# Spectra laid out in 128-row slots, half as many stores of them, and four-slot load rings in the return stage

## The chip, the cores and the metric

The kernel runs on one core of one Trainium2 chip. The metric is the time of one execution on the device in microseconds (us), the median of several runs. Lower is better.

## The reference

The input `x` is (8, 32, 128, 128), batch by channel by image, float32. Two residual layers follow each other. Layer 0, which the change lies in, cut to what matters:

```python
g = _gn(x)                                        # normalised in groups of 4 columns
x_ft = symmetric_padding(rfftshift(jnp.fft.rfft2(g, norm='forward')), im_shape, im_shape)
out_ft = jnp.einsum('bixy,ioxy->boxy', x_ft, multiplier)    # 32 x 32 channels, one matrix per frequency
x = x + jnp.fft.irfft2(irfftshift(out_ft), s=im_shape, norm='forward')
```

Layer 1 is an attention block of Fourier layers, `x = x + _L1_conv_ref(_gn(x), ...)`. It takes the larger part of the time, and the change leaves it as it is.

## The kernel before, in words

Everything is one program, `build`, written engine by engine: each stage is a `Block` in which SyncE, ScalarE (ACT), VectorE (DVE), TensorE (PE) and GpSimd (POOL) have their own instruction streams, and semaphores order them. There is no scheduler; the order in the code is the order on each engine. A stage ends when all engines are through. `wait_ge(*now(s, i, u))` waits for this turn's event, `prev` and `prev2` for that of one and two turns ago (a buffer is free again), `then_inc` reports an event. A DMA adds 16 to its semaphore when it has landed.

Stages, in order: the statistics of the first normalisation; the **spectra stage** (names `s1_`, lines 416 to 583); the **channel mixing** (`s2_`, lines 591 to 768); the **return stage** (`s3_`, lines 771 to 911); then layer 1.

*Spectra stage.* Loop over 32 channels, four per turn (slots `n` 0 to 3). A channel is a tile of 128 image rows by 8 images x 128 columns. SyncE loads it (line 455). TensorE transforms along one axis (L488, 16 matmuls), ScalarE and VectorE copy and scale the result to `rowft` (L523, L559, L564), TensorE transforms along the other (L498, L503), ScalarE copies odd parts to `cross` (L531, L532), VectorE adds and subtracts to `spec` (L576, L578), and POOL mends single rows of it (L476, L477). `spec[n]` holds for each channel 128 partitions (two halves of the batch, 64 frequencies each) by 2 parts `f` (frequency and its mirror) by 2 (`c`, real and imaginary) by 260 floats (4 images x 65 frequencies). `store` (line 441) writes it to the DRAM tensor `xs_d`: SyncE the part f=0, ScalarE f=1, each in 4 DMAs per channel of 64 partitions by 1040 bytes. ScalarE's stores stand in its stream behind the copies for the next channels (`store_minus`, after `odd`), so while it issues them it copies nothing, and they wait for POOL's mending. `spec[n]` is free when its 8 stores have landed, 128 on `stored[n]`.

*Channel mixing.* 16 steps of 8 frequencies along y. Per step and partition a buffer `raw[u]` takes the spectra, 4 slots x 8 images x 65 frequencies, with the partition saying (f, c, input channel). SyncE's `load_x` (lines 619 to 622) fills it with two DMAs, partitions 0 to 63 and 64 to 127. `load_w` (lines 624 to 629) loads the weights of the step in five groups of 13 frequencies, each when TensorE is through with the same group of the step before. ScalarE (partitions 0 to 63) and VectorE (64 to 127) build the matmul operand `mov` from `raw` group by group (`make`, lines 673 to 682, a shared tile), TensorE multiplies (L667), ScalarE copies a part (L691), VectorE folds the results into `res` (L705 to L716), POOL stores them to `ds_d` (L651). The two loads of `raw` are issued behind the fifth weight load of the step before.

*Return stage.* Loop over 32 channels, two per turn. SyncE loads the channel's mixed spectra `sp_in[u]` from `ds_d` (L792) and the channel of the input, `xin[u]` (L800); TensorE transforms back (L818, L830) with ScalarE's copies between (L854); VectorE adds `xin` (L885), ScalarE stores the sum to `x1_d` (L862, `x_d` in the trace) and squares it (L864), VectorE gathers the sums (L890) and the sums of squares (L893) for the next normalisation. Spectrum i+1 is loaded when TensorE is through with the columns of channel i-1, and `xin` of channel i when the add of channel i-2 is done.

## Time and profile before

| | |
|---|---|
| median of 3 runs | 2194.45 us (2192.07 to 2204.52) |
| profiled execution, its own time | 2208.42 us |
| its span, first to last instruction | 2206.7 us |
| mean granted TensorE clock | 0.911 of full speed |
| TensorE busy | 1670.4 us, 76% |
| VectorE busy | 1320.3 us, 60% |
| ScalarE busy | 1073.1 us, 49% |
| POOL busy | 581.1 us, 26% |
| moved by DMA | 384.56 MB in 172710 packets, mean 174 GB/s |

"Busy" is the time in which an engine executes instructions; issuing a DMA and waiting are not in it. The profiled execution is one of its own, so sums of durations are to be set against its 2208.42 us and not against the median. The share of DMA in a stretch is the mean busy share of 16 DMA engines, where a packet counts as busy from its start to its end, however slowly it moves; so share and GB/s are read together. In the rows below a line number is that of the kernel before; POOL, SPq and ACTq are GpSimd and the DMA issues of SyncE and ScalarE.

### The profile page before, as it was taken

To read this page: it belongs to the slowest core of one execution; us is meant where nothing else is said; L and a number is where in the kernel's file an instruction comes from. 1 tells how busy PE (TensorE), PEld (TensorE's weight loads), DVE (VectorE), ACT (ScalarE), POOL (GpSimd) and SP (SyncE) were. 2 spreads that over 40 slices of the span, in tenths; PEclk is the share of its full clock that TensorE was granted. 3 is DMA by queue.
4 is the path that set the end of the run, shared out by engine and by line. 5 is a ranking of instruction groups with operands and counts; after the bars stand their busy time and mean duration, and the time that the engine had idled before them with its cause. 6 is when DMAs were issued, how large, how long until landed. Compare 5 with 4: busy or idle time off the path is not lost. (4 is left out here: it accounts for less than half of the span.)

```text
span 2206.7 us, 104291 instructions
## 1 busy us (share of the span) xinstructions
PE 1670.4 (76%) x43034; PEld 1405.6 (64%) x43034; DVE 1320.3 (60%) x2716; ACT 1073.1 (49%) x2322; POOL 581.1 (26%) x631
## 2 busy tenths in 40 slices
PE   5788244444588499673699999998898799996775
PEld 1687244334488399563466666687686699995665
DVE  3345644435488577798444444464454588884988
ACT  6333344535344266696244444433444355553665
POOL 0255200000000399100344444302010255551110
PEclk9899578787799799897799999999999799997999
DMA  9576699999599488200000000020839333333997
GB/s 381 159 223 212 201 331 315 310 313 303 224 362 365 147 256 247 100 0 0 2 0 0 0 0 0 1 69 29 220 100 251 97 133 133 133 124 134 410 381 303
DMA packets 172710, 384.56 MB, mean 174 GB/s; under 512 B 16224, under 2 KB 102496, under 8 KB 170208
## 3 DMA queue, kind: packets, MB, share of 16 engines
q1 hardware_dynamic: 106080, 274.41, 38.3%
q10 hardware_dynamic: 61952, 92.42, 12.2%
q0 software_dynamic: 4608, 16.78, 1.9%
q8 instruction: 45, 0.74, 0.1%
q14 instruction: 25, 0.20, 0.0%
HBM read 261.52 MB, written 122.03 MB: 174 GB/s over the span
## 5 line engine op out<-in xcount | busy, mean ns | idle before, releaser
L667 PE MATMUL bank<-s_mov,s_w 128*32 128x32 f32 x8320 | 142.2, 241 | 203.3 <-DMA s_w<-in_w 194.8
L1453 DVE COPY s_hx<-bank 128x512 f32<-128x512 f32 x264 | 170.1, 686 | 201.7 <-PE bank L1401 201.7
L667 PEld LDWEIGHTS bank<-s_mov,s_w 128*32 128x32 f32 x8320 | 130.0, 137 | 215.7 <-DMA s_w<-in_w 206.6
L1453 ACT COPY s_hx<-bank 128x512 f32<-128x512 f32 x264 | 141.8, 589 | 196.0 <-PE bank L1401 196.0
L1401 PE MATMUL bank<-s_diag,s_col 32*32 32x256 f32 x8448 | 199.9, 390 | 17.6 <-POOL s_diag L1374 8.1
L1657 PE MATMUL bank<-cst,s_chunk 128*64 128x128 f32 x1536 | 203.9, 291 | 12.0 <-POOL s_chunk L1720 6.4
L1658 PE MATMUL bank<-cst,s_chunk 128*64 128x128 f32 x1536 | 203.9, 291 | 0.0
L1657 PEld LDWEIGHTS bank<-cst,s_chunk 128*64 128x64 f32 x1536 | 189.7, 190 | 21.6 <-POOL s_chunk L1720 6.8
L1658 PEld LDWEIGHTS bank<-cst,s_chunk 128*64 128x64 f32 x1536 | 189.6, 190 | 0.0
L1667 PE MATMUL bank<-cst,s_half 128*128 128x128 f32 x1024 | 128.8, 279 | 41.7 <-ACT s_half L1675 41.7
L1401 PEld LDWEIGHTS bank<-s_diag,s_col 32*32 32x32 f32 x8448 | 111.5, 103 | 74.1 <-issue 48.8
L1667 PEld LDWEIGHTS bank<-cst,s_half 128*128 128x128 f32 x1024 | 119.8, 192 | 49.5 <-ACT s_half L1675 48.9
L1416 PE MATMUL bank<-s_hx,scratch 128*32 128x128 f32 x4224 | 143.5, 277 | 0.5 <-ACT s_flat L1461 0.5
L949 PE MATMUL bank<-cst,s_rowft 128*32 128x66 f32 x8192 | 134.4, 223 | 5.3 <-DVE s_rowft L962 2.8
L949 PEld LDWEIGHTS bank<-cst,s_rowft 128*32 128x32 f32 x8192 | 123.4, 111 | 13.3 <-DVE s_rowft L962 3.0
L1416 PEld LDWEIGHTS bank<-s_hx,scratch 128*32 128x32 f32 x4224 | 107.8, 110 | 36.3 <-issue 28.3
L679 ACT COPY s_mov<-s_raw 64x416 f32<-64x416 f32 x80 | 44.8, 560 | 176.6 <-DMA s_raw<-xs_d 176.5
L1374 POOL TENSOR_TENSOR s_diag<-coef,cst 128x1024 f32<-128x1024 f32 x66 | 127.6, 1933 | 0.0
L1366 POOL TENSOR_TENSOR s_col<-spec_u,img_r 128x128 f32<-128x128 f32 x66 | 30.3, 460 | 359.6 <-PE bank L1401 201.9
L1675 ACT COPY s_half<-bank 128x512 f32<-128x512 f32 x128 | 72.0, 587 | 87.0 <-DVE s_res L2311 61.2
L995 POOL TENSOR_TENSOR s_g<-s_x,gn_scale 128x1024 f32<-128x1024 f32 x32 | 64.5, 2015 | 182.9 <-DMA s_x<-x_d 180.9
L679 DVE COPY s_mov<-s_raw 64x416 f32<-64x416 f32 x80 | 30.0, 375 | 136.9 <-DMA s_raw<-xs_d 134.8
(374 smaller groups left out, 3954.4 us busy)
## 6 DMA issues: line engine op xcount, KB each, us to landing
s_w<-in_w SPq DMA_DIRECT2D x80, 832.0 KB, 18.8
s_x<-in_x SPq DMA_DIRECT2D x96, 512.0 KB, 6.0
s_x<-x_d SPq DMA_DIRECT2D x64, 512.0 KB, 5.2
s_y<-y_d SPq DMA_DIRECT2D x64, 512.0 KB, 4.5
s_raw<-xs_d SPq DMA_DIRECT2D x32, 520.0 KB, 13.7
ds_d<-s_d POOLq DMA_DIRECT2D x32, 512.0 KB, 11.4
s_d<-ds_d SPq DMA_DIRECT2D x32, 512.0 KB, 6.3
x_d<-s_x ACTq DMA_DIRECT2D x32, 512.0 KB, 6.9
```

What stands on the lines that cost most here:

```text
L667: last = nc.tensor.matmul(ps[g][32 * q:32 * q + 32, 32 * jj:32 * jj + 32], wv[:, j, q, :], mcol[:, q, j, :], start=True, stop=True, tile_p ...
L679: copy(mv[p0:p0 + 64, :, f, 0, :, js], rv[u][p0:p0 + 64, :, :, js])
L949: last = nc.tensor.matmul(o[rows, :], rf[:, 4 * h + k, part * N + 32 * q:part * N + 32 * q + 32], K(name), start=(part == 0), stop=(part = ...
L995: nc.gpsimd.tensor_tensor(gv, xin[u][:, :].rearrange("y (m j) -> y m j", j=GRP), gn2_scale[:, :].unsqueeze(2).broadcast_to([P, B * 32, GRP ...
L1374: nc.gpsimd.tensor_tensor(diag[g][:, :].rearrange("p (m k) -> p m k", k=KQ), coef[:, bass.ds(f * 2 * NH, 2 * NH)].unsqueeze(2).broadcast_t ...
L1401: last = nc.tensor.matmul(ps[bank][32 * q:32 * q + 32, 256 * h:256 * h + 256], col[g][rows, c0:c0 + 32], diag[g][rows, 256 * q:256 * q + 256],
L1416: last = nc.tensor.matmul(ps[6][32 * b:32 * b + 32, g * P:(g + 1) * P], probs_t[:, m * 32:(m + 1) * 32], hx[:, m * P:(m + 1) * P], start=( ...
L1453: op(hx5[:, b0:b0 + 2, :, r, :], ps[bank][:, :].rearrange("p (b n c) -> p b n c", b=2, n=8)).then_inc(bank_sb[bank], 1)
L1657: nc.tensor.matmul(bank[0:64, k * N:(k + 1) * N], s, K("inv_re"), start=True, stop=True)
L1658: last = nc.tensor.matmul(bank[64:128, k * N:(k + 1) * N], s, K("inv_im"), start=True, stop=True)
L1667: last = nc.tensor.matmul(bank[:, k * N:(k + 1) * N], half[:, k * N:(k + 1) * N], K("inv_w"), start=True, stop=True)
L1675: nc.scalar.copy(half[:, :], bank[:, :]).then_inc(half_sb[h][u], 1)
```

## The change

In the spectra stage `xs_d` gets another order of axes: it was (f, n, c, channel, q, batch, j) with the frequency along y split into n (16) and q (4), and is (s, f, c, channel, batch, j) with s = 4n + q. `store` writes real and imaginary part in one DMA: 2 DMAs per engine and channel for 4, of 64 partitions by 2 pieces of 1040 bytes. `stored` counts 64 for 128. In the mixing `load_x` fills `raw[u]` with one DMA over 128 partitions, each of 4 pieces of 2080 bytes, where two DMAs had rows of 8320 bytes, and `make` waits for 16 for 32. In the return stage `xin` and `sp_in` have four buffers for two; SyncE issues the loads of the first four channels ahead of its loop, and then spectrum and input of a channel together, when both uses of the slot are done. TensorE and VectorE do the same work with four channels per turn.

```diff
-    xs_d = nc.dram_tensor("xs_d", (2, N // 8, 2, T, 4, B, NF), F32).ap()
+    xs_d = nc.dram_tensor("xs_d", (N // 2, 2, 2, T, B, NF), F32).ap()
...
-            x_in, stored, row_ps = sem("s1_x_in", 4), sem("s1_stored", 4, 128), sem("s1_row_ps", 2, 1)
+            x_in, stored, row_ps = sem("s1_x_in", 4), sem("s1_stored", 4, 64), sem("s1_row_ps", 2, 1)
...
             def store(eng, i, n, f):
                 for par in range(2):
                     p = slice(64 * par, 64 * par + 64)
-                    for c in range(2):
-                        eng.dma_start(xs_d[f, :, c, bass.ds(4 * i + n, 1), :, 4 * par:4 * par + 4, :].rearrange("n o q b j -> n (o q) (b j)"),
-                                      spec[n][p, (2 * f + c) * 2 * ND:(2 * f + c + 1) * 2 * ND]).then_inc(stored[n], 16)
+                    eng.dma_start(xs_d[:, f, :, bass.ds(4 * i + n, 1), 4 * par:4 * par + 4, :].rearrange("s c t b j -> s (t c) (b j)"),
+                                  spec[n][p, f * 4 * ND:(f + 1) * 4 * ND].rearrange("p (c n) -> p c n", c=2)).then_inc(stored[n], 16)
...
-                            dve.wait_ge(stored[n], 128 * i + begins(stored))
+                            dve.wait_ge(stored[n], 64 * i + begins(stored))
...
                     def load_x(n, u):
-                        for f in range(2):
-                            sp.dma_start(raw[u][64 * f:64 * f + 64, :],
-                                         xs_d[f, bass.ds(n, 1), :, :, :, :, :].rearrange("o c t q b j -> (o c t) (q b j)")).then_inc(x_in[u], 16)
+                        sp.dma_start(rv[u].rearrange("p q b j -> p q (b j)"),
+                                     xs_d[bass.ds(4 * n, SLOTS), :, :, :, :, :].rearrange("s f c t b j -> (f c t) s (b j)")).then_inc(x_in[u], 16)
...
-                        eng.wait_ge(*now(x_in, i, u, 32))
+                        eng.wait_ge(*now(x_in, i, u, 16))
...
-            xin = [sb(f"s3_x{u}", CW) for u in range(2)]
-            sp_in = [sb(f"s3_d{u}", CW) for u in range(2)]
+            xin = [sb(f"s3_x{n}", CW) for n in range(4)]
+            sp_in = [sb(f"s3_d{n}", CW) for n in range(4)]
...
-                    load_spectrum(0, 0)
-                    with sp.Fori(0, T // 2 - 1) as i:
-                        turn(i, False)
-                    turn(T // 2 - 1, True)
+                    def load(i, n):
+                        sp.dma_start(sp_in[n][:, :], ds_d[:, bass.ds(4 * i + n, 1), :, :].rearrange("s o b n -> s (o b n)")).then_inc(d_in[n], 16)
+                        sp.dma_start(xin[n][:, :], laid_channel(x, 4 * i + n)).then_inc(x_in[n], 16)
+                    for n in range(4):
+                        load(0, n)
+                    with sp.Fori(1, T // 4) as i:
+                        for n in range(4):
+                            sp.wait_ge(*now(col_ps[1], 2 * i - 2 + n // 2, n % 2))
+                            sp.wait_ge(*now(added[1], 2 * i - 2 + n // 2, n % 2))
+                            load(i, n)
...
-                    def cols(i, u):
-
-                        pe.wait_ge(*now(d_in, i, u, 16))
+                    def cols(i, n):
+                        u = n % 2
+                        pe.wait_ge(d_in[n], 16 * (i + 1))
```

Two places in the order of instructions. The first is ScalarE in the spectra stage, the first turn, from one channel's stores to the next (`s_rowft` is `rowft`, `s_cross` is `cross`). Before:

```order
L445 DMA xs_d<-s_spec 16x4x260 x4
L523 ACTIVATE s_rowft<-bank,gn_scale 128x2x64 x4
L531 ACTIVATE s_cross<-bank 128x130
L532 COPY s_cross<-bank 128x130
L531 ACTIVATE s_cross<-bank 128x130
L532 COPY s_cross<-bank 128x130
L445 DMA xs_d<-s_spec 16x4x260 x4
```

Now:

```order
L444 DMA xs_d<-s_spec 64x2x260 x2
L522 ACTIVATE s_rowft<-bank,gn_scale 128x2x64 x4
L530 ACTIVATE s_cross<-bank 128x130
L531 COPY s_cross<-bank 128x130
L530 ACTIVATE s_cross<-bank 128x130
L531 COPY s_cross<-bank 128x130
L444 DMA xs_d<-s_spec 64x2x260 x2
```

Between the same copies two stores stand where four stood, each of 64 x 2 pieces of 260 floats instead of 16 x 4.

The second is SyncE at the start of the return stage (`s_d` is `sp_in`, `s_x` is `xin`; ISA rows are waits and registers). Before:

```order
L792 DMA s_d<-ds_d 128x1024
L802 UNCONDITIONAL_BRANCH
L802 ISA
L792 ISA
L792 DMA s_d<-ds_d 128x1024
L800 ISA
L800 DMA s_x<-in_x 128x1024
```

Now:

```order
L789 DMA s_d<-ds_d 128x1024
L790 DMA s_x<-in_x 128x1024
L789 DMA s_d<-ds_d 128x1024
L790 DMA s_x<-in_x 128x1024
L793 UNCONDITIONAL_BRANCH
L793 ISA
L789 ISA
```

The rows of now begin at the fifth of eight loads in a row. Before, three loads stood ahead of the first wait that an event of the stage releases; now eight stand ahead of the loop, spectrum and input in turn.

## Rows read from the trace of the kernel before

**Rows 1.** The page, section 2: GB/s moved in each of the 40 slices of 55 us

```profile
GB/s 381 159 223 212 201 331 315 310 313 303 224 362 365 147 256 247 100 0 0 2 0 0 0 0 0 1 69 29 220 100 251 97 133 133 133 124 134 410 381 303
```

**Rows 2.** The page, section 5: the costliest group of the channel mixing

```profile
L667 PE MATMUL bank<-s_mov,s_w 128*32 128x32 f32 x8320 | 142.2, 241 | 203.3 <-DMA s_w<-in_w 194.8
```

**Rows 3.** Stretches of 5 us in the mixing; last columns TensorE clock, DMA share, GB/s

```profile
245.00:250.00 5.00, 0.00 (x0) 0.00 (x0) 4.18 (x10) 0.00 (x0) 0.00 (x0) 0.50 1.00 216
255.00:260.00 5.00, 2.99 (x183) 2.84 (x187) 1.81 (x8) 4.87 (x10) 0.00 (x0) 0.50 1.00 414
315.00:320.00 5.00, 3.22 (x200) 2.88 (x188) 2.90 (x14) 2.05 (x5) 1.07 (x2) 1.00 1.06 221
560.00:565.00 5.00, 4.26 (x257) 3.78 (x252) 4.58 (x19) 4.89 (x11) 0.00 (x0) 0.80 0.17 71
```

**Rows 4.** DMA of the mixing, 250 to 570 us: all packets

```profile
DMA packets 18202, 99.59 MB, mean 311 GB/s; under 512 B 2240, under 2 KB 2240, under 8 KB 16320
```

**Rows 5.** Waits in the spectra stage, 85 to 220 us: total, times, longest

```profile
ACT s_rowft L523 <- issue: 83.2, 29, 4.8
```

**Rows 6.** Timeline of the spectra stage: start us, us, engine, line

```profile
129.58 1.98 PE L488 MATMUL bank<-cst,s_x 128*128 128x128 f32 x16
...
130.61 0.31 ACT L532 COPY s_cross<-bank 128x130 f32<-128x130 f32 x1
...
130.70 0.85 POOL L477 TENSOR_SCALAR s_spec<-s_cross 1x260 f32<-1x260 f32 x1
...
131.83 2.71 ACTq L445 DMA_DIRECT2D xs_d<-s_spec  x4
...
133.19 1.95 PE L488 MATMUL bank<-cst,s_x 128*128 128x128 f32 x16
...
134.13 0.85 POOL L477 TENSOR_SCALAR s_spec<-s_cross 1x260 f32<-1x260 f32 x1
...
223.81 5.33 ACTq L445 DMA_DIRECT2D xs_d<-s_spec  x8
```

**Rows 7.** All instructions on s_spec: ns min/median/max, first and last start us

```profile
L445 ACTq DMA_DIRECT2D xs_d<-s_spec x128: 546/558/1052, 85.0 to 228.5; - x128
...
L576 DVE SCALAR_TENSOR_TENSOR s_spec<-s_cross,cst,bank x64: 473/484/487, 80.4 to 223.0; 128x260 f32<-128x260 f32 x64
```

**Rows 8.** Groups of the return stage, 590 to 715 us

```profile
L885 DVE TENSOR_TENSOR s_x<-bank,s_x 128x512 f32<-128x512 f32 x58 | 38.3, 686 | 10.5 <-PE bank L830 8.8 <-DMA x_d<-s_x 0.9
...
L893 DVE TENSOR_TENSOR s_sumsq<-s_sumsq,s_sq 128x1024 f32<-128x1024 f32 x28 | 34.3, 1225 | 11.1 <-ACT s_sq L864 11.1
```

**Rows 9.** Timeline of the return stage: VectorE's adds of channels 0, 30 and 31

```profile
592.28 0.69 DVE L885 TENSOR_TENSOR s_x<-bank,s_x 128x512 f32<-128x512 f32 x1 [8.07 <-PE bank L830]
...
722.45 1.45 DVE L885 TENSOR_TENSOR s_x<-bank,s_x 128x512 f32<-128x512 f32 x2
...
726.62 1.28 DVE L885 TENSOR_TENSOR s_x<-bank,s_x 128x512 f32<-128x512 f32 x2
```

**Rows 10.** The page, section 6: DMA issues, KB each, us to landing

```profile
s_w<-in_w SPq DMA_DIRECT2D x80, 832.0 KB, 18.8
...
s_raw<-xs_d SPq DMA_DIRECT2D x32, 520.0 KB, 13.7
ds_d<-s_d POOLq DMA_DIRECT2D x32, 512.0 KB, 11.4
```

**Rows 11.** DMA queues of the return stage, 600 to 710 us: ScalarE's

```profile
q10 hardware_dynamic: 3609, 13.14, 29.2%
```

**Rows 12.** DMA queues of the spectra stage, 85 to 210 us: ScalarE's

```profile
q10 hardware_dynamic: 8519, 7.10, 17.1%
```

**Rows 13.** Timeline of the mixing: ScalarE's L691 for two groups in a row

```profile
461.28 0.33 ACT L691 COPY s_plus<-bank 128x208 f32<-128x208 f32 x1
...
463.25 0.33 ACT L691 COPY s_plus<-bank 128x208 f32<-128x208 f32 x1
```

**Rows 14.** All instructions on x_d: ScalarE's store of the return stage

```profile
L862 ACTq DMA_DIRECT2D x_d<-s_x x32: 338/346/393, 594.1 to 728.0; - x32
```

More of the change, by code:

```diff
@@ L463, in _ @@
                     for n in range(4):
[L464 removed]
+                        sp.wait_ge(stored[n], done(stored, T // 4, 64))
                 @block.gpsimd
@@ L789, in _ @@
                 def _(sp):
-                    def load_spectrum(i, u):
-                        sp.wait_ge(*prev2(col_ps[1], i, u))
-                        sp.dma_start(sp_in[u][:, :], ds_d[:, bass.ds(2 * i + u, 1), :, :].rearrange("s o b n -> s (o b n)")
-                                     ).then_inc(d_in[u], 16)
-                    def turn(i, last):
-                        for u in range(2):
-                            if not (last and u):
-                                load_spectrum(i + u, 1 - u)
-                            sp.wait_ge(*prev2(added[1], i, u))
-                            sp.dma_start(xin[u][:, :], laid_channel(x, 2 * i + u)).then_inc(x_in[u], 16)
-                    load_spectrum(0, 0)
-                    with sp.Fori(0, T // 2 - 1) as i:
-                        turn(i, False)
-                    turn(T // 2 - 1, True)
+                    def load(i, n):
[8 more added lines that the diff above has]
+                            load(i, n)
                 @block.gpsimd
@@ L811, in _ @@
                 def _(pe):
[L812 to L814 removed]
+                    def cols(i, n):
+                        u = n % 2
+                        pe.wait_ge(d_in[n], 16 * (i + 1))
                         for h in range(2):
[L816 removed]
+                            pe.wait_ge(*prev2(col_sb[h], 2 * i + n // 2, u))
                             for k in range(4):
[L818 removed]
+                                last = nc.tensor.matmul(ps[2 * u + h][:, k * N:(k + 1) * N], sp_in[n][:, (4 * h + k) * N:(4 * h + k + 1) * N],
                                                         K("fold"), start=True, stop=True)
@@ L822, in turn @@
                     def turn(i, last_turn):
-                        for u in range(2):
-                            if not (last_turn and u):
-                                cols(i + u, 1 - u)
+                        for n in range(4):
+                            u, half_turn = n % 2, 2 * i + n // 2
+                            if not (last_turn and n == 3):
+                                cols(i + (n + 1) // 4, (n + 1) % 4)
                             for h in range(2):
-                                pe.wait_ge(*now(col_sb[h], i, u))
-                                pe.wait_ge(*prev2(added[h], i, u))
+                                pe.wait_ge(*now(col_sb[h], half_turn, u))
+                                pe.wait_ge(*prev2(added[h], half_turn, u))
                                 for k in range(4):
@@ L833, in _ @@
                     cols(0, 0)
-                    with pe.Fori(0, T // 2 - 1) as i:
+                    with pe.Fori(0, T // 4 - 1) as i:
                         turn(i, False)
-                    turn(T // 2 - 1, True)
+                    turn(T // 4 - 1, True)
                     for h in range(2):
@@ L878, in _ @@
                     dve.wait_ge(zeroed, 2)
-                    with dve.Fori(0, T // 2) as i:
-                        for u in range(2):
-                            dve.wait_ge(*now(x_in, i, u, 16))
+                    with dve.Fori(0, T // 4) as quad:
+                        for n in range(4):
+                            i, u = 2 * quad + n // 2, n % 2
+                            dve.wait_ge(x_in[n], 16 * (quad + 1))
                             dve.wait_ge(*prev2(stored, i, u, 16))
@@ L885, in _ @@
                                 nc.vector.tensor_tensor(x1[u][:, 512 * h:512 * h + 512], ps[4 + 2 * u + h][:, :],
-                                                        xin[u][:, 512 * h:512 * h + 512], ALU.add).then_inc(added[h][u], 1)
+                                                        xin[n][:, 512 * h:512 * h + 512], ALU.add).then_inc(added[h][u], 1)
                             for h in range(2):
```

5 lines of the change are left out of this document (1 added, 4 removed).

## The prediction

> **What bounds the kernel now.** I read the slices of the page first. In the channel mixing (about 242 to 575 us, slices 6 to 10) the GB/s row stands at 303 to 331, though the return stage behind it reaches 365 [rows 1]. The costliest group of the page belongs to the mixing: TensorE's matmuls of line 667 are busy for 142 us and idle for 203, and 195 of these end with a load of the weights `s_w` [rows 2]. So in the mixing DMA bounds. The 5 us stretches tell how: the DMA engines are at a share of 1.00 throughout, but move 216 GB/s where only the loads of `raw` are under way (245 to 250 us) and 414 where only weights are (255 to 260). The 216 kind comes back in every step (315 to 320: 221 GB/s at 1.06). Only at the end does DMA run dry (560 to 565: 0.17) [rows 3]. Over 250 to 570 us the mean is 311 GB/s [rows 4]. A full queue that moves half the bytes is the thing to explain. `raw` comes in two loads of 64 partitions, everything else here in 128 rows.
>
> The Trainium skill, SBUF — State Buffer, section on the DMA port swizzle, says that partitions 0 to 63 reach only 8 of the 16 DMA ports of SBUF, and 64 to 127 the other 8, so a 64-partition transfer gets about half the rate. By that rule the 216 beside 414 is explained; the trace agrees in the ratio, 0.52.
>
> In the spectra stage (about 70 to 229 us) I read the waits: ScalarE's row copies of line 523 are preceded by 83 us of "issue", that is ScalarE itself issuing stores [rows 5]. The timeline shows the cycle [rows 6]. The stage takes 31 periods from the first L576 at 80.4 to the last at 223.0 us: 4.60 us per channel [rows 7], while TensorE, where it isn't kept waiting, goes from one L488 (129.58) to the next (133.19) in 3.61 [rows 6]. The return stage is bound by VectorE: its adds L885 start every 4.33 us on average (592.28 to 726.62 over 31 channels), and every 4.17 us (722.45 to 726.62) once the loads have ended; before each L893 it waits for ScalarE's square, 11.1 us over 28 channels, which no load changes [rows 8, 9].
>
> **The mixing, line 621.** Removed: 32 loads of 64 rows of 8320 B. Added: 16 loads of 128 rows in 4 pieces of 2080 B. Bytes are the same: weights 80 x 832 KB = 68.2 MB, `raw` 32 x 520 KB = 17.0 MB, stores `ds_d` 32 x 512 KB = 16.8 MB, in all 102.0 MB [rows 10]. At the present 311 GB/s [rows 4] that is 328 us. After: weights at 414 GB/s [rows 3] take 165 us. Stores in 4096 B rows: the nearest row is ScalarE's queue in the return stage, 13.14 MB in 29.2% of 110 us = 409 GB/s [rows 11], so 41 us. Pieces of 2080 B don't occur; their neighbours are 1040 B rows (7.10 MB in 17.1% of 125 us = 332 GB/s) [rows 12] and 4096 B rows (409). In time of one row on one of the 16 engines that is 50 and 160 ns, on the straight line between them 2080 B take 88 ns, 380 GB/s: 45 us (51 and 42 at the ends). Sum 251 us. The bytes that may still be under way when TensorE finishes, and the stretch at 560 that DMA doesn't bound, are not shortened: measured from the first byte (about 244) to where DMA runs dry (560), it is 316 us now and some 246 then. I take **70 us** off. The ends are 77 (the full difference) and 56 (rows at 332 GB/s, and 3% of the time with a dry queue). Cover that has to hold: per group of 13 frequencies ScalarE needs 1.97 us (L691 at 461.28, again at 463.25 us) [rows 13], VectorE runs in step with it, five groups make 10 us, and TensorE's matmuls need 142/80 = 1.8 us per group [rows 2]. A step of DMA becomes 251/16 = 15.7 us, so all three stay hidden. They are late next only if a step fell towards 10 us. What queues behind what: SyncE issues `raw` for the next step behind the fifth weight load, as before, with one issue less; weights of group 0 follow once TensorE is through group 0. About four weight loads and one `raw` then lie ahead in the queue, so it doesn't run dry. The wait of 16 in place of 32 counts one load where two were counted.
>
> **The spectra stage, lines 445, 457 and 538.** Per channel SyncE and ScalarE issue 2 stores each instead of 4, each with twice the bytes. What of it lies on the path is ScalarE. The cycle over two channels [rows 6]: ScalarE ends its copies L532 (130.92); VectorE and then POOL follow, POOL's last edge ends at 134.98, 4.06 us later. From POOL's end to ScalarE's issue it takes 0.28 (131.55 to 131.83), and the 4 issues take 2.71. These are 7.05 of the 2 x 4.60 = 9.20 us; the other 2.15 are ScalarE's copies L523 to L532 for the next channel and the gaps between. With two issues at the present 2.71/4 = 0.68 each the cycle is 9.20 - 1.36 = 7.84, or 3.9 per channel. The trace has no store of 64x2x260. Lower end for one issue: 0.34, the store of `x_d` [rows 14]; the cycle would give 3.6 per channel, where TensorE's 3.61 decides anyway. Upper end: the issue time goes with the rows, 1.36 each, and nothing is gained. I take 0.68, since the present stores have the same piece of 1040 B and the same 64 partitions, and `x_d` with its 128 rows is issued faster, not slower. Gain (4.60 - 3.90) x 31 = 22 us, and of the 8 issues at the stage's end (5.33 us from 223.81) [rows 6] half go, 2.7 us: **24 us** (0 to 33: 3.61 for 3.90). The transfers themselves are hidden: per channel 0.52 MB in at 414 and 0.53 MB out at 332 GB/s are 2.9 us of 3.9. SyncE's issues fall with ScalarE's and nobody waits for them. Semaphores by 64 for 128 change nothing.
>
> **The return stage, lines 788 to 805.** Four slots for two; loads of three more channels are issued at the start, 8 instead of 3 before the loop. What is late now for some channels (TensorE on its spectrum, and VectorE on TensorE, 8.8 us, 8 of it at the start [rows 8]) goes; VectorE is late next. (4.33 - 4.17) x 31 = 5 us at most. The first `x` comes before the second spectrum, which costs the second channel a load (1.3 us) that TensorE's first 16 matmuls cover. SyncE now waits for the add of a slot before it issues that slot's spectrum too; three further channels are loaded by then, so nothing waits behind it. Ends: 6, and -3 if a full load queue delays the stores `x_d`, for which VectorE already waits 0.9 us in all [rows 8]. I take **4 us**.
>
> **Sum.** 70 + 24 + 4 = 98 us against the profiled execution's own 2208.42: 2110.4. That execution is 14.0 us above the median of the runs, 2194.45, so the median after would be 2096.5; I say **2096 us**. All later stages keep their code and data.
>
> **The rivals.**
> A. *Issues cost by rows.* The doubled stores take twice as long to issue, ScalarE's cycle stays at 4.6, only 74 us go: 2120. For it: one issue takes 0.56 us with 64 rows already [rows 7]. Against: 128 rows of `x_d` take 0.35 [rows 14].
> B. *The merged load is no faster.* `raw` is slow for its source or its place in the queue, not for its 64 partitions: nothing in the mixing, 28 us in all, 2166. For it: `raw` is the only thing here that is read from `xs_d`, so source and partitions are not separated by the trace. Against: the ratio of nearly two, and that the stretches with both kinds (221 GB/s at 1.06) are slow for the weights too, which a slow source alone doesn't explain. The Trainium skill, DMA: Bandwidth & Descriptors, section Rules for kernel authors, holds that transfers to the two halves share the same 16 engines and just serialize; taken alone it would give rival B's time, since two halves then take what one whole takes. The 216 beside 414 GB/s speaks against it.
> C. *Slower: the new layout scatters.* One store now writes 1040 B pieces 260 KiB apart (between engines 1040 KiB, before 520), and the loads read 2080 B pieces 260 KiB apart instead of 8320 B in a row. If HBM takes both at a low rate, the spectra stage is bound by DMA: of 4.60 us the load of `x` leaves 3.3, so it decides from 0.53 MB/3.3 us = 160 GB/s down. At 130 GB/s a channel takes 5.4 us, +24 us, and `raw` 131 us where now all that is above weights and stores is 328 - 206 = 122, +9; less 4: 2223. Against: the 1040 B rows of now, 2080 B and 520 KiB apart, move at 332 GB/s. [...]
>
> **How the numbers follow.** Forecast 0.71, A 0.12, B 0.11, C 0.03, other mishaps 0.03. The range holds forecast and A: at the low end 77 + 33 + 6 = 116 us, 2078, and 4 for the spread between runs, 2074; at the high end 56 + 0 - 3 = 53, 2141, so 2142. It leaves out B and C. A measurement of this kernel can tell about 0.5% (11 us) from no change; forecast, A and B are beyond it: faster 0.94, the same 0.02, slower 0.04.
>
> **What would show it.** Right: stretches of the mixing near 400 GB/s throughout, the stage ending about 95 us earlier, no more 216; L576 every 3.9 us; ACT's L523 with much less than 83 us of issue; L885 every 4.17 to 4.2 us. Wrong: issues of `xs_d` above 1 us (A), stretches of 216 GB/s still there with loads of 128 rows (B), landings of the `xs_d` stores far later than now and a spectra stage above 4.6 us per channel (C).

## The result: 2199 to 2115 us, and the profile after

| | before | after |
|---|---|---|
| median of the runs | 2199.24 us (2192.07 to 2204.52, 4 runs) | 2115.16 us (2113.03 to 2117.45, 4 runs) |
| the profiled execution, time and span | 2208.42 and 2206.7 us | 2117.45 and 2115.7 us |
| spectra stage, first to last add into `s_spec` (L576, now L575), 31 periods | 80.4 to 223.0: 142.6 us | 82.3 to 201.2: 118.9 us |
| mixing, first load of `raw` to the first load of the return stage | 242.2 to 582.2: 340.0 us | 220.4 to 486.9: 266.5 us |
| return stage, first to last add (L885, now L880), 31 periods | 592.28 to 726.62: 134.3 us | 497.93 to 630.95: 133.0 us |
| from there to the end of the span | 1480.1 us | 1484.7 us |

The changed kernel is faster: ratio 0.960, interval 0.9556 to 0.9643. The predicted 2096 us was 19 us too low, inside the range.

The page of the changed kernel, section 2 (GB/s in 40 slices of 53 us) and section 5 (the matmuls of the mixing):

```profile
GB/s 392 156 272 218 295 417 418 415 366 288 366 319 131 252 243 94 0 0 2 0 0 0 0 0 0 46 57 112 206 137 182 120 122 136 129 110 200 385 370 315
...
L665 PE MATMUL bank<-s_mov,s_w 128*32 128x32 f32 x8320 | 142.0, 240 | 130.1 <-DMA s_w<-in_w 115.9
```

The stretch that stood at 303 to 331 [rows 1] now has three slices of 415 to 418 (265 to 423 us). TensorE's matmuls are busy for the same 142 us, but their idle time has fallen from 203 us to 130 [rows 2], and it still ends with the loads of `s_w`. The mixing is bound by DMA as before, at a higher rate.

The changed kernel in stretches of 1 and 5 us (columns as in [rows 3]):

```profile
224.00:225.00 1.00, 0.00 (x0) 0.00 (x0) 0.93 (x3) 0.00 (x0) 0.00 (x0) 0.50 1.02 397
225.00:226.00 1.00, 0.00 (x0) 0.00 (x0) 0.93 (x3) 0.24 (x1) 0.00 (x0) 0.50 1.06 414
310.00:315.00 5.00, 4.46 (x268) 3.98 (x257) 4.67 (x18) 4.59 (x10) 0.55 (x1) 0.83 1.01 410
```

Its DMA, all packets from 250 to 460 us:

```profile
DMA packets 21082, 87.05 MB, mean 415 GB/s; under 512 B 1738, under 2 KB 1738, under 8 KB 21080
```

Until about 227 us only `raw` is loaded, behind it the first weights. The engines' share is as full as before, 1.02 to 1.06, and the rate of `raw` alone is 397 and 414 GB/s in place of 216 [rows 3]. With both kinds under way (310 us) it is 410 in place of 221. The mean of the stage is 415 in place of 311 [rows 4].

All instructions of the changed kernel on `s_spec`, of which the issues of the stores (ns min/median/max, first and last start in us):

```profile
L444 SPq DMA_DIRECT2D xs_d<-s_spec x64: 595/606/1007, 83.7 to 202.4; - x64
...
L444 ACTq DMA_DIRECT2D xs_d<-s_spec x64: 602/625/862, 86.9 to 206.3; - x64
```

The same view of `s_raw` and of `s_d`, whose first starts bound the mixing:

```profile
L619 SPq DMA_DIRECT2D s_raw<-xs_d x16: 383/384/501, 220.4 to 442.9; - x16
```

```profile
L789 SPq DMA_DIRECT2D s_d<-ds_d x32: 332/333/506, 486.9 to 615.9; - x32
```

A doubled store is issued in 0.61 us by SyncE and 0.63 us by ScalarE, where the single one took 0.55 and 0.56 (ScalarE's in [rows 7]): half the instructions at 1.12 times the price. The waits of the spectra stage, 80 to 230 us (total, times, longest):

```profile
ACT s_rowft L522 <- issue: 55.7, 26, 3.3
```

Its DMA from 85 to 205 us (count, KB each, median us to landing):

```profile
xs_d<-s_spec SPq DMA_DIRECT2D x63, 130.0 KB, 3.6
xs_d<-s_spec ACTq DMA_DIRECT2D x62, 130.0 KB, 4.3
```

ScalarE's "issue" ahead of its row copies is 55.7 us over the whole stage, against 83.2 [rows 5]. The doubled stores land after 3.6 and 4.3 us, and no engine's wait in this stage ends with a store to `xs_d`. The timeline of one cycle of two channels, ScalarE's queue with POOL's last edge (before: [rows 6]):

```profile
128.57 0.62 ACTq L444 DMA_DIRECT2D xs_d<-s_spec  x1
...
132.69 0.85 POOL L476 TENSOR_SCALAR s_spec<-s_cross 1x260 f32<-1x260 f32 x1
...
133.74 1.42 ACTq L444 DMA_DIRECT2D xs_d<-s_spec  x2
...
135.26 1.14 ACT L522 ACTIVATE s_rowft<-bank,gn_scale 128x128 f32<-128x128 f32 x4 [3.30 <-issue]
...
136.47 0.63 ACTq L444 DMA_DIRECT2D xs_d<-s_spec  x1
```

From 128.57 to 136.47 us it is 7.90 us for two channels, 9.20 before. POOL's last edge ends at 133.54, ScalarE's two issues follow at 133.74 and take 1.42, and only then come its copies for the next channel (135.26). The chain has the old shape with a shorter middle. The 3.30 us of "issue" ahead of the copies at 135.26 are only in part issuing: 1.42 us are the two issues, and most of the rest is ScalarE waiting for POOL's edge, a wait that this view doesn't name. The prediction called the 83 us of before ScalarE's issuing alone, though its sum over the cycle counts POOL's part rightly.

The groups of the return stage over 500 to 630 us (before: [rows 8]):

```profile
L880 DVE TENSOR_TENSOR s_x<-bank,s_x 128x512 f32<-128x512 f32 x60 | 38.5, 684 | 1.6 <-DMA x_d<-s_x 1.5
...
L888 DVE TENSOR_TENSOR s_sumsq<-s_sumsq,s_sq 128x1024 f32<-128x1024 f32 x31 | 38.0, 1225 | 12.7 <-ACT s_sq L858 12.5
```

The timeline of VectorE's first and last add there:

```profile
497.93 0.69 DVE L880 TENSOR_TENSOR s_x<-bank,s_x 128x512 f32<-128x512 f32 x1 [8.80 <-PE bank L824]
...
630.95 1.28 DVE L880 TENSOR_TENSOR s_x<-bank,s_x 128x512 f32<-128x512 f32 x2
```

Of the 8.8 us on late banks [rows 8], 8 were the first add's, and the first add waits 8.80 us still. Behind it the late banks are gone (they were 0.8 us before). What is left is 12.5 us on ScalarE's square over 31 channels, as 11.1 over 28 before, with 1.5 us on the stores of `x_d`. The adds come every 133.0/31 = 4.29 us, against 4.33.

### The profile page after: what moved, and what is told of

It is laid out like the page before. It is cut to its first block and busy times, and to the rows that moved or that the text cites. A ratio compares the mean times of both kernels' runs of the same rounds, so it can differ in the third digit from the quotient of the medians.

```text
span 2115.7 us, 103846 instructions
## 1 busy us (share of the span) xinstructions
PE 1667.8 (79%) x43034; PEld 1405.5 (66%) x43034; DVE 1320.1 (62%) x2716; ACT 1073.4 (51%) x2322; POOL 581.5 (27%) x631
## 5 line engine op out<-in xcount | busy, mean ns | idle before, releaser
L665 PEld LDWEIGHTS bank<-s_mov,s_w 128*32 128x32 f32 x8320 | 130.2, 134 | 141.9 <-DMA s_w<-in_w 133.1
L1173 ACT ACTIVATE spec_v<-s_low_v,g_i 128x256 f32<-128x256 f32 x256 | 102.6, 493 | 8.1 <-PE bank L1148 4.1
```

The costliest lines, as they stand in the source:

```text
L665: last = nc.tensor.matmul(ps[g][32 * q:32 * q + 32, 32 * jj:32 * jj + 32], wv[:, j, q, :], mcol[:, q, j, :], start=True, stop=True, tile_p ...
L1173: last = nc.scalar.activation(imag[:, h, j, :], LV3[:, j, :], ACT.Copy, scale=g_i[:, bass.ds(n * HJ + h * JT + j, 1)])
```

## The experiments

Times of the stages are from each kernel's own profile. "Mixing" is, as in the table, from the first load of `raw` to the first load of the return stage. Ratios are against the kernel before on the same chip, so for absolute times a few us between kernels of different groups say little.

### Mixing: the two halves again, in the new layout

```diff
-    sp.dma_start(rv[u]..., xs_d[bass.ds(4 * n, SLOTS), :, ...])
+    for f in range(2):
+        sp.dma_start(rv[u][64 * f:64 * f + 64]..., xs_d[bass.ds(4 * n, SLOTS), f, ...])
```

> The changed kernel with raw again loaded by two DMAs, partitions 0 to 63 and 64 to 127, but from the new layout (pieces of 2080 B). Port theory (a transfer to one half of the partitions moves at half rate and holds up its neighbours): from the first load of raw to the first load of the return stage it is 340 us again, as before the change, where the changed kernel has 266; stretches of 5 us at about 216 GB/s with a DMA share of 1.0 come back; the whole about 72 us slower than the changed kernel, near 2187. Rival (the old source with its rows of 8320 B was slow, or its place in the queue): 266 us stay, 2115 in all.

Loads of `raw`, and the first and last of the return stage's:

```profile
L620 SPq DMA_DIRECT2D s_raw<-xs_d x32: 598/609/939, 219.0 to 479.7; - x32
...
L790 SPq DMA_DIRECT2D s_d<-ds_d x32: 332/333/502, 525.8 to 653.4; - x32
```

Stretches with `raw` alone and with both kinds:

```profile
224.00:229.00 5.00, 0.00 (x0) 0.00 (x0) 4.11 (x11) 2.19 (x4) 0.00 (x0) 0.50 1.07 217
310.00:315.00 5.00, 3.21 (x200) 2.87 (x188) 0.47 (x3) 0.00 (x0) 0.29 (x1) 1.00 1.06 233
```

Mixing 306.8 us, whole 2156.64 us (2152.00 to 2162.86), ratio 0.9800 [0.9745, 0.9856]. Against the changed kernel 40.3 us of the mixing are lost by nothing but the split at partition 64. Where only `raw` is loaded, the rate is back at half (217 GB/s at a share of 1.07), and with weights beside it at 233. But it is neither of the two numbers that were expected (340 and 266 us): 33 us of the 73.5 stay gained with the old halves. The control has two loads as well, each of all 128 partitions and two of a step's four slots:

```diff
+    for h in range(2):
+        sp.dma_start(rv[u][:, 2 * h:2 * h + 2]..., xs_d[bass.ds(4 * n + 2 * h, 2), ...])
```

> The changed kernel with raw loaded by two DMAs again, but each over all 128 partitions and two of the four slots. Port theory: as fast as one DMA, 266 to 270 us for the mixing, no stretch below 380 GB/s while the queue is full. Rival (it is the number of DMAs, or that one load waits for the other): between 300 and 340 us.

The same two rows of its trace:

```profile
L620 SPq DMA_DIRECT2D s_raw<-xs_d x32: 383/384/907, 220.7 to 444.7; - x32
...
L790 SPq DMA_DIRECT2D s_d<-ds_d x32: 332/333/656, 488.2 to 616.6; - x32
```

Mixing 267.5 us, whole 2116.24 us (2115.08, 2117.39), ratio 0.9611 [0.9547, 0.9675]. The traces of seven kernels whose mixing is that of the changed one give 266.5 to 268.1 us, so the number of loads costs nothing that shows; half of the partitions does. Expected was also no full stretch below 380 GB/s: there is one (366 at 255 us), as there is in the changed kernel (372 at 255 us). This settles rival B: the merged load is faster, and not for its source or its place in the queue.

### Which partitions

```diff
+    for lo, hi in ((32, 96), (0, 32), (96, 128)):
+        sp.dma_start(rv[u][lo:hi]..., xs_d[...][lo:hi])
```

> The changed kernel with raw loaded by three DMAs: partitions 32 to 95 (64 rows that reach as many ports of SBUF as 128 do, by the page's map), 0 to 31, and 96 to 127 (each only half of the ports). Port theory: the first moves at full rate and the other two, which are half the bytes, at half, so half of the 74 us comes back: about 303 us for the mixing. Rival (64 rows or fewer are slow whatever the rows, since each of 16 engines gets 4 or 2): 340 us or more.

The same two rows (48 loads, of 64 and of 32 rows):

```profile
L620 SPq DMA_DIRECT2D s_raw<-xs_d x48: 332/482/693, 220.8 to 479.8; - x48
...
L790 SPq DMA_DIRECT2D s_d<-ds_d x32: 332/333/454, 526.6 to 654.1; - x32
```

Mixing 305.8 us (2147.76 us; ratio 0.9754 [0.9681, 0.9827]). The number that was expected came, but by luck: it took half of 74 us, while the two halves cost 40 (above), and half of that would give 287 us. So the two loads of a quarter each, half of the bytes, lose as much as two halves with all of them; why is open, and this run by itself separates nothing. A cleaner one followed. Both loads have 64 rows, as the halves do, and both write partitions 32 to 95, the second into a spare buffer. (The second reads rows 32 to 95 of the step's 128 source rows, so that rows 32 to 63 are read twice and 96 to 127 not at all; the bytes are the same.)

```diff
+    for lo, to in ((32, rv[u]), (64, side[u])):
+        sp.dma_start(to[32:96]..., xs_d[...][lo - 32:lo + 32])
```

> Two DMAs of 64 rows per step, as in e1, with the same bytes and pieces, but both write partitions 32 to 95 (the second into a buffer that nothing reads). Left out: partitions 0 to 31 and 96 to 127 of raw stay zero, and raw takes the wrong channels, so the result isn't the reference's. Port theory (what counts is which ports of SBUF the rows reach, not how many rows there are): mixing 266.5 us from the first load of raw on, no stretch near 216 GB/s. Rival (64 rows, four per engine, are slow as such): 307 us as in e1.

The same two rows:

```profile
L622 SPq DMA_DIRECT2D s_raw<-xs_d x16: 594/604/687, 225.3 to 449.0; - x16
...
L795 SPq DMA_DIRECT2D s_d<-ds_d x32: 332/333/571, 492.1 to 620.3; - x32
```

(These 16 are the loads into `raw`; as many went to the spare buffer.) Mixing 266.8 us, whole 2118.85 us (2118.32, 2119.38), ratio 0.9650 [0.9594, 0.9706]. Two loads of 64 partitions each move at the full rate when the 64 lie in the middle, and at half when they are 0 to 63 and 64 to 127. Not how many partitions a load touches counts here, but which. That is what the Trainium skill, SBUF — State Buffer, section on the DMA port swizzle, says: each half of the partitions reaches 8 of the 16 ports, and by its table the middle has both kinds. These runs agree, with 306.8 against 266.8 us; ports as such no trace shows, and the quarter loads stay unexplained.

### Layout and piece length

The third layout keeps the rows of 8320 B of before and puts the two halves behind each other, so that one load of 128 partitions has one row each. The four stores stay. The return stage is the new one.

```diff
-    xs_d = nc.dram_tensor("xs_d", (2, N // 8, 2, T, 4, B, NF), F32).ap()
+    xs_d = nc.dram_tensor("xs_d", (N // 8, 2, 2, T, 4, B, NF), F32).ap()
...
-    for f in range(2):
-        sp.dma_start(raw[u][64 * f:64 * f + 64, :], xs_d[f, bass.ds(n, 1), ...])
+    sp.dma_start(raw[u][:, :], xs_d[bass.ds(n, 1), ...])
```

> The merged load alone: a third layout, (n, f, c, channel, q, batch, j), lets one DMA fill the 128 partitions with rows of 8320 B, while the stores stay 4 per engine and channel of 16x4x260 as before the change. Return stage as changed. Port theory: mixing 263 us, 3 less than with 2080 B pieces; spectra stage as before the change, 4.60 us per channel from L576 to L576 (142.6 us in all); whole 2115 + 22 - 3 = 2134. Rival (part of the gain in the mixing comes from the new source pieces): mixing above 270.

The same two rows:

```profile
L620 SPq DMA_DIRECT2D s_raw<-xs_d x16: 332/333/425, 242.1 to 461.5; - x16
...
L789 SPq DMA_DIRECT2D s_d<-ds_d x32: 332/333/497, 504.9 to 631.8; - x32
```

Mixing 262.8 us, spectra stage 141.7 (80.8 to 222.5), whole 2135.17 us (2127.67 to 2136.27), ratio 0.9698 [0.9648, 0.9748]. Both come as expected. With the rows of 8320 B the merge alone takes 340.0 to 262.8, 77 us, and the pieces of 2080 B give 3.7 of them back (one trace with long rows against 266.5 to 268.1 in seven): that is all that the changed layout costs the mixing. What it buys is in the spectra stage, 142 to 119 us.

So why is the kernel with halves in the new layout 33 us faster than before (306.8 against 340.0)? The nearest guess was the shorter pieces. The old kernel, each half load cut into four of one piece per row:

```diff
     for f in range(2):
-        sp.dma_start(raw[u][64 * f:64 * f + 64, :], xs_d[f, ...])
+        for q in range(4):
+            sp.dma_start(rv[u][64 * f:64 * f + 64, q]..., xs_d[f, ..., q, :, :])
```

> The kernel before, with each of its two loads of raw cut into four, one for each of the 4 slots, so that its rows of 8320 B become pieces of 2080 B; still 64 partitions at a time. e1 showed 307 us for the mixing where the kernel before takes 340. Theory (the 33 us between them come from the length of the pieces: long ones at half rate hold up the weights of engines that have run ahead): about 307 us here. Rival (they come from the place of the data in the new layout, or from fewer DMAs): 340 us. Spectra stage and return stage as before the change; the whole 2171 in the first case.

The same two rows (128 loads of 64 rows of 2080 B):

```profile
L622 SPq DMA_DIRECT2D s_raw<-xs_d x128: 468/468/907, 244.5 to 539.6; - x128
...
L793 SPq DMA_DIRECT2D s_d<-ds_d x32: 332/333/343, 587.2 to 718.2; - x32
```

Mixing 342.7 us, whole 2199.32 us (2176.20 to 2210.07, 8 runs), ratio 0.9960 [0.9913, 1.0008]. Short pieces alone bring nothing. The explanation fell, and what is left are the place of the rows in DRAM and the number and order of the loads (eight here, two in the other). It stays open.

### Spectra stage: four stores in the new layout, and who issues

```diff
+    for c in range(2):
+        eng.dma_start(xs_d[:, f, c, ...], spec[n][p, (2 * f + c) * 2 * ND:(2 * f + c + 1) * 2 * ND].unsqueeze(1))
```

> The changed kernel with real and imaginary part stored by separate DMAs again, 4 per engine and channel of 64x260, into the new layout. Theory (ScalarE's issues set the period of the spectra stage): 31 periods of L576 in about 142 us again, where the changed kernel has 119, so the whole about 22 us slower than the changed kernel, 2137; mixing 266.5 us. Rival (the new layout, not the number of issues, made the spectra stage faster): 119 us stay.

Its instructions on `s_spec`, ScalarE's issues of the stores:

```profile
L445 ACTq DMA_DIRECT2D xs_d<-s_spec x128: 473/492/1246, 85.1 to 223.8; - x128
```

ScalarE's issues behind POOL's edge in one cycle, and the landings from 85 to 205 us:

```profile
130.62 2.44 ACTq L445 DMA_DIRECT2D xs_d<-s_spec  x4
```

```profile
xs_d<-s_spec ACTq DMA_DIRECT2D x108, 65.0 KB, 3.6
xs_d<-s_spec SPq DMA_DIRECT2D x108, 65.0 KB, 2.9
```

Spectra stage 80.5 to 217.6: 137.1 us, mixing 268.0, whole 2138.38 us (2136.69, 2140.06), ratio 0.9739 [0.9682, 0.9796]. The stage was expected near the old 142. It is 5.5 us shorter; a store of 64 rows of one piece of 1040 B is issued in 0.49 us, where 16x4 rows took 0.56, and four of them in each of 15.5 cycles of two channels account for some 4 of the 5.5. The rest, 137.1 to 118.9 us, is the doubled stores' own: in the cycles shown the issues on the chain take 2.71 us before, 2.44 here and 1.42 in the changed kernel, and 15.5 times 1.02 is 16 of these 18. So of the 23.7 us some 5 belong to a simpler pattern and 18 to the halved number. Stores of 65 KB land after 3.6 and 2.9 us here, and after 3.6 and 2.8 in the kernel before: the scattered layout by itself delays none.

If ScalarE's issues are the middle of the chain, SyncE could take them over:

```diff
 # SyncE's loop, behind the load and its own store
+    store_minus(sp, i, n)
 # ScalarE's loop
-    store_minus(i - (n == 0), (n + 3) % 4)
```

> The changed kernel with all stores of the spectra issued by SyncE, so ScalarE issues none. Theory (what is left of the spectra stage above TensorE's 3.61 us per channel is ScalarE's issuing and its wait for POOL): period from 3.84 to 3.61 to 3.7 us, 31 periods in 112 to 115 us instead of 119, whole 4 to 7 us faster than the changed kernel. Rival (SyncE, which then waits for POOL in order and issues 2.9 us per channel, or DMA, becomes late): 119 us or more.

Waits of its spectra stage, 85 to 205 us, and its stores:

```profile
ACT s_rowft L530 <- PE bank L495: 66.0, 29, 3.3
...
PE bank L495 <- DMA s_x<-in_x: 9.0, 18, 1.2
```

```profile
L444 SPq DMA_DIRECT2D xs_d<-s_spec x128: 595/603/1473, 83.4 to 211.4; - x128
```

Spectra stage 81.9 to 206.3: 124.4 us, whole 2120.80 us (2116.69 to 2124.99), ratio 0.9614 [0.9572, 0.9656]. The stage is 5.5 us longer, as the rival had it; the expected 112 to 115 us didn't come. ScalarE's wait on itself is gone, but now it waits 66.0 us on TensorE, and TensorE in turn on its input `s_x` (9.0 us): on SyncE the four stores (3.1 us per channel) and their waits for POOL's edges stand ahead of the loads of the next channel. Off one engine's path it landed on another's.

### Return stage: the rings, the square, the stores

The changed kernel with the return stage of before (two buffers each of `x` and spectrum, L788 to L805 of before):

```diff
-    xin = [sb(f"s3_x{n}", CW) for n in range(4)]
-    sp_in = [sb(f"s3_d{n}", CW) for n in range(4)]
+    xin = [sb(f"s3_x{u}", CW) for u in range(2)]
+    sp_in = [sb(f"s3_d{u}", CW) for u in range(2)]
...
```

> The changed kernel with the return stage of before (two slots, old order of SyncE's loads). Theory (VectorE bounds the return stage, so the deeper rings give nothing, and what they give is lost at its start): from the first load of the return stage to the last add of VectorE 144.4 us as before the change, beside 144.1 with the rings; whole within 2 us of the changed kernel. Rival (the rings were worth the forecast 4 us and hide it behind a slow start): 148 us, the whole 4 us slower.

Groups of its return stage, 500 to 630 us:

```profile
L883 DVE TENSOR_TENSOR s_x<-bank,s_x 128x512 f32<-128x512 f32 x58 | 38.3, 686 | 4.8 <-DMA x_d<-s_x 2.3 <-PE bank L828 2.1
...
L891 DVE TENSOR_TENSOR s_sumsq<-s_sumsq,s_sq 128x1024 f32<-128x1024 f32 x30 | 36.8, 1225 | 11.9 <-ACT s_sq L862 11.9
```

Adds from 497.28 to 634.26 us: 137.0 us against 133.0, and 147.7 us from the first load, which is the rival's 148 and not the theory's 144.4. But the whole is 2111.29 us (2110.91 to 2124.21), ratio 0.9635 [0.9582, 0.9688], no slower than the changed kernel: all that follows the last add took 1475.0 us in this profile and 1484.7 in that one, with the same code. The other traces help here. Up to the second half of the last add the three kernels with two slots (before, this one and e9_short_pieces) took 134.9, 137.6 and 135.1 us, and the eight with four slots and otherwise the same stage 132.6 to 135.4, 133.6 in the changed kernel. On the mean that is 135.9 against 133.7: the deeper rings by themselves look worth some 2 us in the stage, which the whole time can't show. In both forms VectorE waits 12 us for ScalarE's square, which comes between its sum and its sum of squares. So the next kernel adds each square one channel later, with two buffers for it:

```diff
-    dve.wait_ge(*now(squared, i, u))
-    nc.vector.tensor_tensor(acq[:, :], acq[:, :], sq[:, :], ALU.add)
+    if not (first and n == 0):
+        add_square(2 * i + u, 1 - u)
```

> The changed kernel with VectorE adding the squares of a channel one channel later, from two buffers, so that it needn't wait for ScalarE's square (0.37 to 0.47 us per channel, 12.8 us in all). Theory (VectorE's chain bounds the return stage, and only with its wait gone do the deeper rings pay): period of the adds from 4.29 to about 3.9 us (TensorE 3.6 to 4.0, DMA 1.57 MB at 409 to 414 GB/s 3.8), the stage 10 to 12 us shorter. Rival (DMA or TensorE bounds it already at 4.2): 0 to 3 us. And with DMA at 3.8 us per channel the old two-slot rings could not have followed.

Groups of its return stage, 500 to 620 us:

```profile
L880 DVE TENSOR_TENSOR s_x<-bank,s_x 128x512 f32<-128x512 f32 x57 | 36.9, 686 | 12.9 <-DMA x_d<-s_x 9.4 <-issue 2.0 <-PE bank L824 1.1
...
L892 DVE TENSOR_TENSOR s_sumsq<-s_sumsq,s_sq 128x1024 f32<-128x1024 f32 x27 | 32.9, 1218 | 0.0
```

Its DMA of 510 to 620 us:

```profile
DMA packets 11091, 40.42 MB, mean 367 GB/s; under 512 B 1224, under 2 KB 1224, under 8 KB 11090
...
x_d<-s_x ACTq DMA_DIRECT2D x26, 512.0 KB, 6.8
```

Adds from 498.60 to 628.79 us: 130.2 us, 2.8 less than in the changed kernel and not the 10 to 12 that the theory had; whole 2109.34 us (2108.35 to 2109.96), ratio 0.9568 [0.9527, 0.9609]. The wait for the square is gone and a new one stands in its place: VectorE waits 9.4 us for stores of `x_d`, since it writes into one of two buffers whose store is still under way (two periods of 4.20 us less 1.3 for the add leave 7.1 for a store, and half of the stores take over 6.8 to land). Both edits together, SyncE's stores and late squares (the two diffs above):

> Both edits together, stores of the spectra on SyncE and late squares. If they are independent the gains add: 14 to 18 us below the changed kernel, 2097 to 2101. If one of them is nothing, its rival above shows here too.

2119.28 us (2111.38 to 2122.00), ratio 0.9606 [0.9572, 0.9640], spectra stage 82.1 to 207.0, which is 124.9 us, and 129.9 us of adds (to the second half of the last) where late squares alone have 130.8. In the stages the loss of the one is kept beside the gain of the other. The whole missed the 2097 to 2101 that were expected, and is only 1.5 us below the stores on SyncE alone.

The last run gives `x1` four buffers, so that an add waits for the store of four channels before:

```diff
-    x1 = [sb(f"s3_x1_{u}", CW) for u in range(2)]
+    x1 = [sb(f"s3_x1_{n}", CW) for n in range(4)]
...
-    dve.wait_ge(*prev2(stored, i, u, 16))
+    dve.wait_ge(stored[n], 16 * quad + begins(stored))
```

> The kernel of i2_late_squares with one thing more: the return stage has four buffers of x1 in place of two, each with its own semaphore for its store to x_d, so that VectorE's add into a buffer waits for the store of four channels before. Theory: in i2_late_squares VectorE stood 9.4 us on the stores to x_d in 120 us of the stage, and only those; with four buffers that wait is gone, the period of the adds falls from 4.20 to between 3.85 and 4.0 us (VectorE's own chain is 1.28+1.23+1.22 us and two gaps of 0.2), the first to the last add takes 119 to 124 us in place of 130.2, and the whole 2099 to 2104 us against 2109. Rival: the stage is bound by its traffic by then. A channel moves three times 512 KB, at 4.20 us 374 GB/s, and TensorE in i2_late_squares waited 10.5 us for s_d as well; then VectorE's wait moves from x_d to the banks of L824 behind late loads, the adds keep 128 to 131 us, and the whole stays within 3 us of i2_late_squares.

The same groups of the last kernel:

```profile
L881 DVE TENSOR_TENSOR s_x<-bank,s_x 128x512 f32<-128x512 f32 x62 | 41.3, 686 | 1.2 <-PE bank L824 0.6
L893 DVE TENSOR_TENSOR s_sumsq<-s_sumsq,s_sq 128x1024 f32<-128x1024 f32 x32 | 39.0, 1219 | 0.1
```

VectorE's timeline over one channel and the next:

```profile
557.14 1.36 DVE L881 TENSOR_TENSOR s_x<-bank,s_x 128x512 f32<-128x512 f32 x2
558.70 1.23 DVE L886 TENSOR_TENSOR s_sum<-s_sum,s_x 128x1024 f32<-128x1024 f32 x1 [0.20 <-DVE s_x L881]
559.84 1.22 DVE L893 TENSOR_TENSOR s_sumsq<-s_sumsq,s_sq 128x1024 f32<-128x1024 f32 x1
560.98 1.37 DVE L881 TENSOR_TENSOR s_x<-bank,s_x 128x512 f32<-128x512 f32 x2
```

DMA in 40 slices of 510 to 620 us, and all packets from 500 to 600 us:

```profile
GB/s 346 411 417 419 416 423 413 420 419 396 417 410 416 416 390 417 419 410 413 420 404 420 402 408 411 408 417 423 408 407 420 408 413 413 398 338 207 191 48 143
...
DMA packets 11254, 41.01 MB, mean 410 GB/s; under 512 B 1247, under 2 KB 1247, under 8 KB 11251
```

Adds from 496.23 to 614.73 us: 118.5 us, 3.82 per channel, which is slightly below the expected span. Whole 2104.23 us (2099.14 to 2107.94, 6 runs), the upper end of what was expected, ratio 0.9546 [0.9503, 0.9588]. VectorE's adds waited 1.2 us in all of this stretch, and its own instructions with a gap of 0.20 us fill the 3.84 us from one channel to the next. The rival's bound by traffic at 4.20 us per channel wasn't there: the same three transfers of 512 KB per channel now move at 410 GB/s on the mean where they moved at 367. But at 3.82 us they are at their own end too: 410 GB/s is the rate of the full queues in the mixing (415), and TensorE is busy for 4.80 to 5.00 us of every stretch of 5 us from 520 to 590. VectorE, TensorE and DMA are at their ends together, so whether a faster VectorE alone would gain more isn't shown. This is the fastest kernel of the study. The interval of its ratio just overlaps that of the changed kernel; its six runs all lie at least 5 us below the four of that one (from 2113.03), though these are of another group, and the stage that was edited is 14.5 us shorter.

## Why the prediction was right, and where it was off

The two spans are 91.0 us apart. By the table above:

| stage | forecast | measured |
|---|---|---|
| mixing | -70 | -73.5 |
| spectra, 31 periods | -21.7 | -23.7 |
| spectra, the stage's end | -2.7 | 0 |
| before the spectra's first add | 0 | +1.9 |
| return stage, first load to first add | | +1.0 |
| return stage, 31 periods | -4 in all | -1.3 |
| all that follows | 0 | +4.7 |
| sum | -98 | -90.9 |

**Mixing.** The step was right in mechanism and size. That loads of the two halves are what halved the rate is shown by the pair of two halves (306.8) and two middles (266.8). That the loss isn't only `raw`'s was seen in the forecast at 221 GB/s for both kinds, and the stage gained accordingly. The long rows measured 77 us. The estimate of 380 GB/s for pieces of 2080 B charged them 4 us against 414; between the two layouts they cost 3.7, and `raw` alone moved at 397 and 414 GB/s in its first stretches. The close match has some luck in it: with the measured mean of 415 GB/s the forecast's sum is 246 us for the bytes, 82 less than 328 where it had 77, and the stage gained 8.5 less than that where the forecast had taken back 7. The cover held: TensorE's matmuls still wait for the weights.

**Spectra.** The cycle was forecast at 7.84 us for two channels and is 7.90 in the one shown, 3.84 per channel over the stage. The unknown price of a doubled issue was taken as 0.68 us, and the median is 0.63 (two in a row with their gap take 1.42). Rival A (1.36 us each) is refuted by that row. **The term that failed is the 2.7 us at the stage's end.** From the last add to the first load of `raw` it took 242.2 - 223.0 = 19.2 us before and 220.4 - 201.2 = 19.2 after. Halving ScalarE's last issues doesn't shorten the end, which the timeline explains:

```profile
203.01 3.92 ACTq L444 DMA_DIRECT2D xs_d<-s_spec  x4
...
204.71 0.85 POOL L476 TENSOR_SCALAR s_spec<-s_cross 1x260 f32<-1x260 f32 x1
...
213.19 7.19 POOL L643 MEMSET s_mov<- 128x8320 f32 x1 [7.63 <-issue]
```

The last stores have to wait for POOL's last edge, which ends at 205.56, so ScalarE's last issue ends 5.7 us behind the last add where it ended 6.1 behind it before [rows 6]. And the first load of `raw` waits, in both kernels, for POOL's clearing of `mov`, which starts 12.0 us behind the last add in both (235.02 before) and takes 7.19. What fills the 6 us between the last issue and this clearing, no view names.

**Return stage.** This term was mis-sized: 4 us were forecast and 1.3 measured between the adds. The step "what is late now goes, VectorE is late next" was right (the waits on late banks are gone from its rows), but of the 8.8 us of such waits only 0.8 lay behind the first add, and the first add's 8 stayed. So 4.33 became 4.29, not 4.17 to 4.2. The wait for the square stayed, 12.5 us, and the stores of `x_d` took 1.5 in place of 0.9. The period of 4.17 came from the last channels, when no load is under way any more; that this is what makes it shorter wasn't tested. The floor that was named (VectorE with its wait for the square) was a floor of the code as written, and i6_four_x1 shows it to be 3.84 once the square and the store are taken off it. From the first load to the first add it took 11.0 us for 10.1 before, but 10.7 with the old return stage in the changed kernel, so little of it is the new order of the loads.

**Later stages and the base.** Their code is the same, and they took 4.7 us more, which is within what they vary by: from the second half of the last add to the end of the span the fourteen traces have 1473.8 to 1486.3 us. The largest single part of the 19 us is the base: the forecast took the 14.0 us by which the profiled execution of before stood above the median of three as a constant to be deducted. The profiled execution after stands only 2.3 us above its median. That is 11.7 us; the steps of the sum make up the other 7. The median of before was 2199 to 2205 us wherever it was taken again. So the base was low by 5 to 10 us, which the median of three couldn't tell. The ratio of 0.955 that was forecast, 2096 by 2194.45, compares with 0.960 measured.

**The rivals.** B would have needed stretches of 216 GB/s with a full queue and loads of 128 partitions, and there are none: the lowest stretches at a share near 1 have 368 and 372 GB/s (250 to 260 us), those behind them up to 465 us 403 and more. C would have needed spectra above 4.6 us per channel and late landings: 3.84 us, and 3.6 to 4.3 us to landing for twice the bytes, against 2.8 to 3.6 before; with four stores in the new layout it was 2.9 and 3.6. The pitches of 260 and 1040 KiB cost nothing that shows, by these landings and by the 266.5 us against 262.8 with long rows. The Trainium skill, DMA: Bandwidth & Descriptors, section Latency and other measured facts, has 207 GB/s at a row pitch of 512 KiB, 164 at 2 MiB and half the full rate at 4 and 8 MiB; our pitches aren't among them, and no run here has one of those.

## What to carry to other kernels

When a DMA queue is full (share near 1) and its bytes are half of what another stretch moves, look at which partitions its transfers touch before anything else: a load split at partition 64 moved at half the rate, itself and what was queued with it (217 and 233 GB/s), and one load over all 128, or two over all 128, got it back. Layouts in DRAM are worth choosing for what they let one DMA do; here pieces of 2080 B instead of 8320 B cost 4 us and halved the issues of an engine in the middle of a chain, worth 18 to 24. And a ring has to be deepened where the wait is: four load buffers by themselves gave some 2 us of the stage and nothing measurable in the whole, while the late square and four buffers of the stored result took 14.5 us off the same stage. Whether these need the four load buffers beneath them, no run here shows.

## What the runs showed of the chip

- The issue of a DMA depended on its pattern more than on its bytes. ScalarE took 0.35 us for 128 rows of `x_d` [rows 14], 0.49 for 64 rows of one 1040 B piece, 0.56 for 16x4, 0.63 for 64x2. SyncE took 0.38 for the load of 128 rows in four pieces and 0.61 for a load of 64 such rows; with rows of 8320 B in one piece 0.33 for 128 and 0.48 for 64. In each pair 64 rows were dearer to issue than 128.
- The penalty of the two halves differed with their source: 40 us in the new layout, 77 in the old one (340.0 against 262.8), with the same bytes and, of the split kernels, the same number of loads. Shorter pieces alone didn't bring the difference; what does stays open.
- Stretches with the same code differ by several us between executions (2111 to 2124 us over four runs of one kernel), so in the whole time 3 us of one stage can't be told by a few runs; the experiments on the return stage are read by the span of the adds.
